# Second attention of a two-block transformer: the place of the negated maxima and of the output's transposed product

## What was changed

Three instructions or groups change places; nothing is added or removed. On DVE the negation for tile c+2 is written at the end of turn c, right behind the last group's maximum, where it was the first instruction of the next turn, behind the statistics and the rotation. On PE the output's product goes ahead of the four transposes of the sums. On ACT the copy of the turned output goes ahead of the copy of the sums.

```diff
 # PE, turn
-                    if g == 1 and tile_exists(i, c - 2):
-                        values_turned(i, c - 2)
                     if g == 1 and tile_exists(i, c - 3):
                         wait(pe, b_ot, t - 2)
                         nc.tensor.matmul(banks(0)[:, 352:480], OT, AOF, start=True, stop=True).then_inc(b_y.sem, 1)
+                    if g == 1 and tile_exists(i, c - 2):
+                        values_turned(i, c - 2)
 # ACT, turn
-                    if g == 0 and tile_exists(i, c - 2):
-                        values_copy(i, c - 2)
                     if g == 0 and tile_exists(i, c - 3):
                         wait(act, b_otr, t - 2)
                         nc.scalar.activation(OT, banks(0)[:, 352:480], ACT.Copy).then_inc(b_ot.sem, 1)
+                    if g == 0 and tile_exists(i, c - 2):
+                        values_copy(i, c - 2)
 # DVE, turn
-                if tile_exists(i, c + 1):
-                    wait(dve, b_max, 4 * t + 8)
-                    wait(dve, b_q1tr, t + 2)
-                    nc.vector.tensor_scalar(QP[(c + 1) % 4][:, :, 24], MX[:, (c + 1) % 2, :], -1.0 / MSCALE, None,
-                                            ALU.mult).then_inc(b_m.sem, 1)
                 for g in range(4):
                     if tile_exists(i, c + 2):
                         wait(dve, b_s, 4 * t + g + 9)
                         nc.vector.reduce_max(by_group(MX[:, c % 2, :], g),
                                              PS[:, 2:4, :].rearrange("p b (r k) -> p b r k", k=256), axis=AX.X
                                              ).then_inc(b_max.sem, 1)
+                    if g == 3 and tile_exists(i, c + 2):
+                        wait(dve, b_max, 4 * t + 12)
+                        wait(dve, b_q1tr, t + 3)
+                        nc.vector.tensor_scalar(QP[(c + 2) % 4][:, :, 24], MX[:, c % 2, :], -1.0 / MSCALE, None,
+                                                ALU.mult).then_inc(b_m.sem, 1)
```

## The computation

```python
q = x @ Wq; k = x @ Wk; v = x @ Wv          # x after LayerNorm
k, v = repeat each key head 4 times
q, k = rope(q), rope(k)
scores = jnp.einsum('bhqd,bhkd->bhqk', q, k) / jnp.sqrt(jnp.float32(D))
p = jax.nn.softmax(scores, axis=-1)
o = jnp.einsum('bhqk,bhkd->bhqd', p, v)
return o.transpose(0, 2, 1, 3).reshape(B, S, D) @ Wo
```

## Where the time went without the edit

| | |
|---|---|
| time, median of 3 runs | 1731.55 us (1731.05 to 1733.79) |
| the profiled execution: its own time, span of its trace | 1733.39 us, 1731.5 us |
| PE, DVE, ACT, POOL busy over the span | 1188.0, 1020.8, 672.8, 791.1 us |
| mean granted TensorE clock | 0.842 of full speed |
| first to last row maximum of the second attention (L1961) | 1009.6 to 1285.1 us |
| from 1100 to 1160 us: PE, DVE, ACT busy | 51.92, 47.30, 40.46 us of 60, clock 0.91 |

### Its profile

How to read it: one execution, slowest core, us unless ns; L and a number is a source line. 1 busy time by engine, 2 the same in 40 slices (tenths; PEclk the granted TensorE clock), 3 DMA queues, 4 the chain that set the end, 5 groups by cost and what they waited for, 6 DMA issues and landing times.

```text
span 1731.5 us, 31813 instructions
## 1 busy us (share of the span) xinstructions
PE 1188.0 (69%) x10584; PEld 861.0 (50%) x10585; DVE 1020.8 (59%) x2671; ACT 672.8 (39%) x1035; POOL 791.1 (46%) x989
## 2 busy tenths in 40 slices
PE   2198578885298118698965458888884085989762
PEld 2098456664198103597952224444443034979621
DVE  6546667777446893243666757787866841335533
ACT  1054257773054002254521136666762022545310
POOL 0523435552524257666667432221200476666676
PEclk9999699996599559799987659998985587999986
DMA  9233134430132001455631100000000013656422
GB/s 364 68 93 107 46 102 160 160 106 1 59 94 74 18 34 49 152 188 173 192 103 50 35 13 2 1 0 0 0 1 1 26 48 125 199 164 192 146 62 61
DMA packets 100090, 150.12 MB, mean 87 GB/s; under 512 B 21520, under 2 KB 54928, under 8 KB 99216
## 3 DMA queue, kind: packets, MB, share of 16 engines
q1 hardware_dynamic: 58768, 75.30, 13.4%
q0 software_dynamic: 20480, 41.98, 8.2%
q10 hardware_dynamic: 20736, 31.47, 5.5%
HBM read 74.16 MB, written 74.45 MB: 86 GB/s over the span
## 4 chain that ended last, share of the span: by engine, by line
PE 36%; POOL 18%; DVE 17%; issue 15%; DMA 7%; SPq 3%; ACT 3%; DVEq 0%; ACTq 0%; POOLq 0%
POOL AREA L1098 10%; POOL slots_top L624 8%; PE PS L908 5%; PE PS L845 5%; DMA AREA<-results_top,ROW 3%; PE PS L930 3%; PE PS L298 3%; PE PS L300 2%; PE PS L299 2%; PE PS L1789 2%; DVE AREA L1961 2%; SPq L1346 2%; DVE XN L407 2%; PE PS L1776 2%; PE PS L1764 2%
## 5 line engine op out<-in xcount | busy, mean ns | idle before, releaser
L624 POOL DMA_INDIRECT slots_top<-XN,ROW x320 | 317.3, 992 | 364.8 <-DVE ROW L578 225.0
L1098 POOL DMA_INDIRECT AREA<-results_top,ROW x320 | 305.6, 955 | 239.4 <-DMA results_top<-AREA 89.3
L1009 DVE SCALAR_TENSOR_TENSOR AREA<-PS,AREA 128x512 f32<-128x512 f32 x96 | 66.5, 693 | 231.5 <-ACT AREA L983 231.3
L908 PE MATMUL PS<-WGU,AREA 128*128 x768 | 186.8, 387 | 0.0
L1961 DVE TENSOR_REDUCE AREA<-PS 128x4 f32<-128x1024 f32 x128 | 156.8, 1225 | 40.2 <-PE PS L1764 37.8
L1881 ACT ACTIVATE AREA<-PS,AREA 128x1024 f32<-128x1024 f32 x128 | 142.9, 1116 | 89.2 <-PE PS L1776 87.1
L908 PEld LDWEIGHTS PS<-WGU,AREA 128*128 128x128 f32 x768 | 141.9, 195 | 16.7 <-ACT AREA L972 0.7
L417 PE MATMUL PS<-IDF,XN 128*128 128x128 f32 x192 | 48.6, 410 | 129.4 <-DVE XN L407 129.4
L1379 POOL TENSOR_TENSOR AREA<-AREA 128x1536 f16<-128x1536 f32 x32 | 92.9, 2904 | 85.2 <-ACT AREA L1594 85.2
L930 PEld LDWEIGHTS PS<-WD,AREA 128*128 128x128 f32 x768 | 100.2, 192 | 12.7 <-DVE AREA L1004 8.2
L930 PE MATMUL PS<-WD,AREA 128*128 x768 | 102.1, 276 | 6.3 <-DVE AREA L1004 6.3
(11 more groups left out here) (257 smaller groups left out, 3134.2 us busy)
## 6 DMA issues: line engine op xcount, KB each, us to landing
AREA<-slots_top SPq DMA_DIRECT2D x96, 256.0 KB
results_top<-AREA ACTq DMA_DIRECT2D x96, 256.0 KB, 2.3
slots_top<-ZERO SPq DMA_DIRECT2D x24, 512.0 KB, 3.4
AREA<-slots_top SPq DMA_DIRECT2D x48, 128.0 KB
results_top<-AREA ACTq DMA_DIRECT2D x48, 128.0 KB, 2.3
AREA<-query_rows SPq DMA_DIRECT2D x48, 128.0 KB, 2.8
slots_top<-XN,ROW POOLq DMA_INDIRECT x320, 2.2
AREA<-results_top,ROW POOLq DMA_INDIRECT x320, 2.5
```

The lines of the kernel that those rows point to most:

```text
L624: nc.gpsimd.indirect_dma_start(out=L.xs[q], out_offset=bass.IndirectOffsetOnAxis(ap=ROW[:, n:n + 1], axis=0), in_=XN[:, t * D:(t + 1) * D] ...
L908: ins = nc.tensor.matmul(o, XTF[:, v, j * P:(j + 1) * P], w, start=True, stop=True)
L1009: nc.vector.scalar_tensor_tensor(out=HF[:, v, :4 * P].rearrange("p (j h) -> p j h", h=P), in0=got, scalar=1.0 / SX, in1=HA[:, :4 * P].rear ...
L1098: nc.gpsimd.indirect_dma_start(out=slots[L.tag][u][:, c * D:(c + 1) * D], out_offset=None, in_=L.ys[g * GT // L.tiles], in_offset=bass.Ind ...
```

## Timing with the edit

Change in run time: +0.94%.

The changed kernel is slower. Its median was 1750.17 us in ten runs against 1733.9 us in ten runs of the kernel before; the ratio is 1.0094, with a 95% interval of 1.0075 to 1.0114. The two intervals overlap from 1.0103 to 1.0114; 1.011 is some 19 us.

What follows compares the result with a forecast made beforehand. No engine was taken to bound the second attention, but a ring of waits from maximum to maximum: 0.21 us added less 0.07 us removed, 0.14 us in 25 turns, 3.5 us. Forecast 1735.0 us, range 1729.0 to 1740.0.

Steps and rivals of the forecast that it cites:

- only change places: Second attention, PE: transposes and product swap order, so PE issues the next maximum's scores no earlier; no cost was given.
- The ring: Second attention's chain of waits, last maximum to next turn's group 1 scores: moved negation adds 0.14 us a turn, 3.5 us.
- off the ring: Waits shortened without gain: PE's 9.7 us for negated maxima, VectorE's 18.1 us before the residual add.
- The rival of the prediction: Second attention: earlier transposes and product free some 0.2 us in each of 25 turns, giving 1726.5 us; chance 0.18 faster.
- ScalarE's order: Second attention, ScalarE: swapping its two copies keeps their sum; no cost was given.

## Afterwards

### Why the prediction was wrong

The forecast was 1735.0 us, 3.5 us slower; measured were 1750.17 us, 16.3 us slower. The direction was right; the size was not, and the larger part of the loss came in a way that the prediction did not have.

**The main cause.** TensorE's granted clock falls to 0.50 more often inside the second attention. A turn is the work on one tile of 128 tokens; in the 24 middle ones of the 31 turns, TensorE was at half clock for 65 us after and for 34 us before. In a turn where it falls, the stretch from the scores of group 1 to those of group 2 took 3.20 us, against 2.06 us in an undisturbed turn (one at full clock; the median of the eight shortest is 8.46 us after and 8.23 us before). Turns with the clock down make 13.5 of the 19.0 us that the 24 turns grew; the other 5.5 us are the longer undisturbed turn. Most of the added half clock, 21 of 31 us, came with the one part of the change on TensorE: with the output's product put ahead of the transposes of the sums and nothing else, the kernel took 1744.31 us against 1733.07 us, at 55 us of half clock. With ScalarE's copies alone swapped it took 1735.39 us, at 31 us, and with the negation alone moved 1744.58 us against 1733.4 us, at 34 us. The last 10 us at half clock are in the trace of all three moves together; no run shows what brings them.

**The step that failed** was that the two PE pieces, the transposes of the sums and the output's product, "only change places" and so cost nothing. The prediction had no term for TensorE's clock. Swapping these two alone cost 11.2 us. In the kernel before, 9 of the 24 turns had already been over 0.8 us above the undisturbed 8.23 us; such turns were in view (turns took "8 to 11 us"), and so was a clock of 0.91, but no price was put on what a new order of work might do to them. The swap also lengthens the undisturbed turn, by 0.04 us.

**The ring** (last maximum, statistics, rotation, first maximum, scores) was right as a mechanism and was mis-sized. The prediction had 0.14 us a turn: 0.21 us added behind the last maximum and 0.07 us taken away ahead of the first. In the changed kernel the statistics start 0.23 us later against the maximum's end, the distance between the two maxima went from 2.24 to 2.43 us, and with the negation moved alone an undisturbed turn was 0.18 us longer. The negation's own share behind the maximum was 0.12 us and not 0.07 us; the gap ahead of it, 0.03 us, was smaller than the estimated 0.06 us. Times 32 turns, and not 25, that is 5.8 us against 3.5 us. The 0.07 us for an independent small instruction ahead of the first maximum was right: one more of that size added 0.07 us. With the negation moved alone the kernel took 1744.58 us, 5.5 to 13.7 us slower. The direction was forecast from this term alone; that the clock went the same way was not foreseen.

**What was to be off the ring** stayed off it. PE's 9.7 us of waiting for the negated maxima went, and its wait for the first maximum rose from 6.7 to 12.3 us. DVE's wait before the residual add fell from 18.1 to 10.3 us, and nothing got faster by it.

**The rival of the prediction**, that the earlier transposes and product free 0.2 us a turn, did not happen: in no variant was the undisturbed turn shorter than the 8.23 us of before.

**ScalarE's order** was said to keep the sum of the two copies. It cost 0.03 us in an undisturbed turn and 1.0014 (0.9991 to 1.0037) in time: none that can be measured.

The Trainium skill, "TensorE: Matmul & The Clock Gate", section "Part 1: The HAM clock gate", says that the gate knows two states, 1.2 and 2.4 GHz, set by how busy PE has lately been. The trace agrees on the two levels: 0.50 and 1.00 in the granted clock. In its section "A second HAM failure mode: psum-queue depth-cycling" the same page tells of a kernel in which frequent short idle spells of PE between groups of matmuls make the gate go to and fro. The trace is in line with that: in an undisturbed turn after, PE stands idle 0.48 us before the scores of group 1, 0.23 us before a group of transposes and 0.17 us before the scores of group 0, and the clock falls while PE is busy 201.92 us of 229.90. But the amount of idle time does not tell the kernels apart: in an undisturbed turn PE was idle 1.16 us before (8.23 less 7.07) and 1.20 us after (8.46 less 7.26), and 1.16 us both with the product alone ahead, where the clock fell more, and with the copy alone ahead, where it did not.

**What stays open.** No run shows by which property of the new PE order the clock falls more often. One more DVE instruction, which changes no order and adds 0.07 us a turn, raised the half clock from 34 to 48 us and the time by 0.39% (0.15 to 0.64); the moved negation, which adds 0.18 us, left it at 34 us in the one execution profiled. So it is neither the length of the turn alone nor, by what was tried, the order alone. What lies beyond the ring's 5.8 us in the 11.2 us of the negation alone is not settled either. Its profiled execution was 13.0 us longer, of which 8.6 us lie outside the stretch from the first to the last row maximum of the second attention, at 20 us more of half clock; and in its timed runs the mean clock of the whole kernel was 0.8394, against 0.8417 before. The clock is where that time went, but whether the edit or chance moved it is not shown.

### What to carry to other kernels

In a stage where TensorE is busy most of the time but pauses briefly several times a turn, compare turns one by one before costing a reorder: take the undisturbed turn, and count how many turns lie above it and at what clock. A reorder that looks neutral at full clock can cost much more than its visible price, here 11.2 us where 0.04 us in each of 32 turns are 1.3 us, so on TensorE it has to be measured. And work put straight behind the instruction whose result it reads gives up the overlap that independent work had there: 0.23 us here for an instruction of 0.20 us, which in its old place, behind independent work, cost 0.07 us.

### What the runs showed of the hardware that was not expected

- The granted clock fell to half for 3.4 or 6.8 us at a time while PE was busy 87% of the time (183.57 of 210.92 us) with no pause over 0.93 us. It did so in every variant, with pauses of 0.8 to 0.85 us at most.
- Neither the length of a turn nor PE's order sets this alone. With no order changed, a turn longer by 0.07 us took the half clock from 34 to 48 us; and two different reorders, with undisturbed turns of 8.26 and 8.27 us, gave 31 and 55 us.
- Each further microsecond at half clock went with 0.44 us of time in the attention ((26.9 - 13.4) / (64.9 - 34.1)).
- One profiled execution of the changed kernel took 5038.47 us, with matmuls of the expert layers (L908) at 1286 ns against 387 ns in the kernel before. Its granted clock is shown as 1.00, but its trace holds no clock record at all, so that figure says nothing of the clock, and what slowed TensorE is not known.
